# A fused decoder layer: the last cross-attention product as three rounded products, x loaded into the residual's tile, the context loaded in two parts, another order

### Which function is being tuned?

```python
h  = layernorm(x)
x  = x + softmax16heads(h @ Wq.T / sqrt(D), h @ Wk.T, h @ Wv.T) @ Wff.T + bff      # self-attention
h  = layernorm(x)
kp, vp, qp = ctx @ Wk.T, ctx @ Wv.T + bv, h @ Wq.T + bq
x  = x + softmax(qp @ kp.T / sqrt(D)) @ vp @ Wo.T + bo                             # cross-attention, one head
h  = layernorm(x)
scores = (h @ q_proj.T @ router.T) @ rk.T / sqrt(48) + mask                        # 2048 slots
out = x + h + gate * (softmax(top8(scores)) @ aux_values[top8])                    # gate from variance and a small MLP
```

### What was edited?

m2 and u are kept as a rounded part and the rest, and the product of the two runs as three rounded products; u's rest is subtracted by VectorE, in a step of its own that drains the bank. The tile xr is gone: x is loaded into x1 once the previous batch has left it, and the bias is added there. These two are now steps of a stream R that stand behind the last product in the list. The context load is issued as partitions 0 to 111 and 112 to 124. ORDER and LAST are new, and the scratch for GpSimd's DMA descriptors is halved.

```diff
 ORDER = (
...
-    ("A", "score", 0), ("F", "norm", 0), ("A", "share", 0), ("X", "query", 0), ("A", "qk", 1), ("A", "qk", 2),
-    ("N", "norm", 0), ("F", "turn", 0), ("G", "sum", 1), ("A", "prob", 0), ("X", "score", 0), ("A", "score", 1),
-    ("G", "sum", 2), ("G", "sum", 3), ("F", "route", 0), ("X", "score", 1), ("A", "share", 1), ("N", "spread", 0),
-    ("A", "qk", 3), ("A", "mix", 0), ("X", "prob", 0), ("A", "prob", 1), ("X", "prob", 1), ("F", "learn", 0),
-    ("A", "score", 2), ("A", "share", 2), ("X", "mix", 0), ("F", "score", 0), ("A", "mix", 1), ("A", "prob", 2),
-    ("G", "sum", 4), ("G", "sum", 5), ("F", "score", 1), ("A", "score", 3), ("F", "top", 0), ("X", "mix", 1),
-    ("G", "sum", 6), ("F", "score", 2), ("A", "share", 3), ("X", "out", 0), ("A", "mix", 2), ("A", "prob", 3),
-    ("G", "sum", 7), ("F", "score", 3), ("A", "mix", 3), ("N", "center", 0), ("X", "out", 1), ("F", "top", 1),
+    ("A", "score", 0), ("G", "sum", 1), ("A", "share", 0), ("X", "query", 0), ("F", "norm", 0), ("A", "prob", 0),
+    ("A", "qk", 1), ("G", "sum", 2), ("G", "sum", 3), ("A", "qk", 2), ("F", "turn", 0), ("X", "score", 0),
+    ("A", "score", 1), ("N", "norm", 0), ("F", "route", 0), ("X", "score", 1), ("F", "learn", 0), ("A", "share", 1),
+    ("A", "mix", 0), ("F", "score", 0), ("A", "qk", 3), ("X", "prob", 0), ("G", "sum", 4), ("A", "prob", 1),
+    ("F", "score", 1), ("X", "prob", 1), ("A", "score", 2), ("G", "sum", 5), ("A", "share", 2), ("F", "top", 0),
+    ("X", "mix", 0), ("A", "mix", 1), ("X", "mix", 1), ("G", "sum", 6), ("A", "prob", 2), ("F", "score", 2),
+    ("A", "score", 3), ("N", "spread", 0), ("G", "sum", 7), ("A", "share", 3), ("X", "out", 0), ("X", "out", 1),
+    ("R", "load", 0), ("A", "mix", 2), ("A", "prob", 3), ("R", "bias", 0), ("F", "score", 3), ("A", "mix", 3),
+    ("N", "center", 0), ("F", "top", 1),
 )
...
-        m1, m2 = sb("m1", [P, C * D]), sb("m2", [P, C * D])
+        m1 = sb("m1", [P, C * D])
+        m2_at = (nc.sbuf_base + 31) // 32 * 32
+        m2 = (sb("m2_hi", [P, C, D], F32R), sb("m2_lo", [P, C, D], F32R))
...
-        xr = sb("xr", [R, T, D])
...
+        xnxT_at = (nc.sbuf_base + 31) // 32 * 32
         xnxT = sb("xnxT", [P, C, S])
-        uT = xnxT
+        gT_at = (nc.sbuf_base + 31) // 32 * 32
         gT = sb("gT", [P, C, S])
+        uT = (nc.alloc_sbuf_tensor_at("uT_hi", [P, C, S], F32R, offset=xnxT_at),
+              nc.alloc_sbuf_tensor_at("uT_lo", [P, C, S], F32R, offset=gT_at))
...
+            def load_ctx(b):
+                src = row(ctx, b).rearrange("(p j) d -> p j d", j=KC)
+                for part in (slice(0, R), slice(R, KP)):
+                    sp.dma_start(cxv[part], src[part]).then_inc(ctx_loaded, 16)
...
             def next_xr(b, _):
-                if isinstance(b, int) and b == B - 1:
+                if isinstance(b, int) and b == 0:
                     return
-                wait_drained(sp, "X", FILL["X", "enter", 0] + 1, b)
-                sp.dma_start(xr[:, :, :], tiles(row(x, b + 1))).then_inc(xr_loaded, 16)
+                wait_drained(sp, "X", FILL["X", "out", T - 1], b - 1)
+                sp.dma_start(x1[:, :, :], tiles(row(x, b))).then_inc(xr_loaded, 16)
...
-            def bias_x(b, k):
-                if k == 0:
-                    pool.wait_ge(xr_loaded, 16 * (b + 1))
-                    apart(pool)
-                    pool.dma_start(xr[:, :, :], bff[:, :].unsqueeze(1).to_broadcast([R, T, D]), accum_op=ALU.add)\
-                        .then_inc(xr_biased, 16)
+            def bias_x(b, _):
+                pool.wait_ge(xr_loaded, 16 * (b + 1))
+                apart(pool)
+                pool.dma_start(x1[:, :, :], bff[:, :].unsqueeze(1).to_broadcast([R, T, D]), accum_op=ALU.add)\
+                    .then_inc(xr_biased, 16)
...
             def x_mixed(b, part):
                 j = FILL["X", "mix", part]
-                copy_out("X", j, b, uT[:, 2 * part:2 * part + 2, :], chunks("X", j))
+                wait_full(act, "X", j, b)
+                nc.scalar.copy(uT[0][:, 2 * part:2 * part + 2, :], chunks("X", j)).then_inc(uT_hi, 1)
...
             def x_enter(b, _):
                 dve.wait_ge(xr_biased, 16 * (b + 1))
                 for t in range(T):
-                    wait_drained(dve, "X", FILL["X", "out", t], b - 1)
-                for t in range(T):
                     j = FILL["X", "enter", 0] + t
                     wait_full(dve, "X", j, b)
-                    nc.vector.tensor_tensor(x1[:, t, :], bank("X", j)[0:R, :], xr[:, t, :], ALU.add)\
+                    nc.vector.tensor_tensor(x1[:, t, :], bank("X", j)[0:R, :], x1[:, t, :], ALU.add)\
                         .then_inc(drained["X"][j % banks["X"]], 1)
...
+            def u_lo(b, part):
+                j = FILL["X", "mix", part]
+                dve.wait_ge(uT_hi, 2 * b + part + 1)
+                lo(uT[1][:, 2 * part:2 * part + 2, :], bank("X", j)[:, 0:2 * S].rearrange("p (c s) -> p c s", c=2),
+                   uT[0][:, 2 * part:2 * part + 2, :]).then_inc(drained["X"][j % banks["X"]], 1)
...
-                filled("X", job, product(bank("X", job)[0:R, :],
-                                         [(uT[:, c, t * R:(t + 1) * R], m2v[:, c, :]) for c in range(C)]))
+                filled("X", job, product3(bank("X", job)[0:R, :], [(both(uT, ALL, c, slice(t * R, (t + 1) * R)), both(m2, ALL, c, ALL))
+                                                                   for c in range(C)]))
...
-    nc = bacc.Bacc("TRN2", target_bir_lowering=False, num_devices=1, dynamic_dma_scratch_size=8192)
+    nc = bacc.Bacc("TRN2", target_bir_lowering=False, num_devices=1, dynamic_dma_scratch_size=4096)
```

More of the change, by code:

```diff
@@ L150, in build @@
         wffT = sb("wffT", [P, C, D])
-        m1, m2 = sb("m1", [P, C * D]), sb("m2", [P, C * D])
+        m1 = sb("m1", [P, C * D])
+        m2_at = (nc.sbuf_base + 31) // 32 * 32
+        m2 = (sb("m2_hi", [P, C, D], F32R), sb("m2_lo", [P, C, D], F32R))
+        over_m2 = nc.alloc_sbuf_tensor_at("over_m2", [P, 2 * C, D], F32, offset=m2_at)
         rkS = sb("rkS", [RS, N], F32R)
@@ L246, in build @@
         summed, agg_stored = sem("summed"), sem("agg_stored")
-        xT_hi, qk_hi, rq_hi = sem("xT_hi"), sem("qk_hi"), sem("rq_hi")
+        xT_hi, qk_hi, rq_hi, uT_hi, m2_hi = (sem(f"{n}_hi") for n in ("xT", "qk", "rq", "uT", "m2"))
         small_loaded, mask_loaded = sem("small_loaded"), sem("mask_loaded")
@@ L304, in iteration @@
             def iteration(i):
-                batch = {"N": i + 1, "A": i, "X": i - 1, "F": i - 2, "G": i - 3, "W": 0}
+                batch = {"N": i + 1, "A": i, "R": i, "X": i - 1, "F": i - 2, "G": i - 3, "W": 0}
                 for s, name, arg in with_setup() if isinstance(i, int) and i == 0 else ORDER:
@@ L343, in build @@
         xwk, xwv, xwq, woT = (weight(a) for a in (cx, m1, sc, big))
-        staged = [weight(a) for a in (cx, m1, m2)]
+        staged = [weight(cx), weight(m1), over_m2[:, 0:C, :]]
         rk32 = wffT[0:RS, :, :].rearrange("p c d -> p (c d)")
@@ L349, in build @@
         over_d = oT[:, 0, 0:P]
-        bv_rows = uT[:, :, 0:R]
-        m1v, m2v = weight(m1), weight(m2)
+        bv_rows = xnxT[:, :, 0:R]
+        m1v = weight(m1)
         CENTERED = 3
@@ L370, in build @@
         late = [over[0:R, T * n:T * n + T, :] for n in range(12)]
-        late += [xa[:, :, :], va[:, :, :, :].rearrange("p t h d -> p t (h d)"), *halves(wffT), xr[:, :, :]]
+        late += [xa[:, :, :], va[:, :, :, :].rearrange("p t h d -> p t (h d)"), *halves(wffT)]
         late += [*halves(weight(m1)), rows_of(big), rows_of(big[:, T * D:]), rows_of(cx), rows_of(cx[:, T * D:]),
-                 rows_of(cx[:, 2 * T * D:]), *halves(weight(m2)), x1[:, :, :]]
+                 rows_of(cx[:, 2 * T * D:])]
+        late += [over_m2[0:R, T * n:T * n + T, :] for n in range(4)] + [x1[:, :, :]]
         LATE = len(late)
@@ L414, in _ @@
             small(gbc[:, :], gate_bias.partition_broadcast(R))
-            sp.dma_start(xr[:, :, :], tiles(row(x, 0))).then_inc(xr_loaded, 16)
+            sp.dma_start(x1[:, :, :], tiles(row(x, 0))).then_inc(xr_loaded, 16)
             def after_split(_, n):
@@ L439, in first_ctx @@
                 sp.wait_ge(setup_drained, FILLED)
-                sp.dma_start(cxv, row(ctx, 0).rearrange("(p j) d -> p j d", j=KC)).then_inc(ctx_loaded, 16)
+                load_ctx(0)
             def next_cxT(b, t):
@@ L451, in next_ctx @@
                 wait_full(sp, "X", FILL["X", "mix", 1], b)
-                sp.dma_start(cxv, row(ctx, b + 1).rearrange("(p j) d -> p j d", j=KC)).then_inc(ctx_loaded, 16)
+                load_ctx(b + 1)
             def store_moments(b, _):
@@ L500, in load_agg @@
                     wait_full(sp, "A", FILL["A", "mix", NB - 1], B - 1)
-                elif k < 17:
+                elif k < 16:
                     wait_drained(sp, "X", FILL["X", "enter", 0] + 1, B - 1)
-                elif k < 19:
+                elif k < 18:
```

(21 more changed lines are left out.)

### What did one profiled run look like?

How to read it: one execution, slowest core, us unless ns; L and a number is a source line. 1 busy time by engine, 2 the same in 40 slices (tenths; PEclk the granted TensorE clock), 3 DMA queues, 4 the chain that set the end, 5 groups by cost and what they waited for, 6 DMA issues and landing times.

```text
span 2862.7 us, 55334 instructions
## 1 busy us (share of the span) xinstructions
PE 2639.3 (92%) x18578; PEld 2019.0 (71%) x18578; DVE 2069.2 (72%) x4010; ACT 1436.4 (50%) x4246; POOL 706.7 (25%) x652
## 2 busy tenths in 40 slices
PE   6899999999999999999999999999999999999830
PEld 3577777777777777777887777778777777787610
DVE  4446777777777777777777877777777777777641
ACT  2345554455555444555555545555545455555343
POOL 0001222222222222222222222222222222222244
PEclk8899999999999999999999999999999999999965
DMA  5223444444444444444444444454444454533799
GB/s 172 80 71 85 114 124 124 100 137 133 125 122 117 127 107 117 134 132 130 116 119 130 107 117 133 129 134 114 119 132 102 121 134 128 133 105 107 198 238 176
DMA packets 131875, 360.91 MB, mean 126 GB/s; under 512 B 21233, under 2 KB 25841, under 8 KB 123601
## 3 DMA queue, kind: packets, MB, share of 16 engines
q1 hardware_dynamic: 67826, 198.76, 24.8%
q0 software_dynamic: 64000, 161.52, 23.5%
HBM read 287.70 MB, written 43.15 MB: 116 GB/s over the span
## 4 chain that ended last, share of the span: by engine, by line
PE 71%; DVE 10%; issue 8%; ACT 5%; DMA 2%; POOL 1%; SPq 1%; DVEq 1%; another core or an unknown queue 0%; POOLq 0%; ACTq 0%
PE psX L1043 34%; PE psA L1043 13%; PE psA L1052 7%; PE psF L1043 6%; PE psA L1109 5%; PE psA L1132 4%; ACT pa L628 3%; PE psX L1052 3%; DVE nmax L846 2%; ACT paT L591 1%; DMA vg<-in_L_ffn_aux_values,idx 1%; DVE stats_F L759 1%; DVE nx L786 1%; DVE stats_F L812 1%; DVE qk_lo L824 1%
## 5 line engine op out<-in xcount | busy, mean ns | idle before, releaser
L564 POOL DMA_INDIRECT vg<-in_L_ffn_aux_values,idx x512 | 511.4, 999 | 1264.9 <-DVE agg L944 912.5
L628 ACT ACTIVATE pa<-psA,nmax 112x224 f32<-112x224 f32 x1024 | 443.6, 449 | 222.0 <-issue 117.7
L846 DVE TENSOR_REDUCE nmax<-psA 112x4 f32<-112x896 f32 x256 | 267.1, 1085 | 156.1 <-PE psA L1109 156.0
L944 DVE SCALAR_TENSOR_TENSOR agg<-vg,wt,agg 112x512 f32<-112x512 f32 x420 | 314.8, 749 | 85.2 <-DMA vg<-in_L_ffn_aux_values,idx 69.8
L1043 PE MATMUL psX<-big,gT 128*112 128x375 f32 x1024 | 333.4, 478 | 1.3 <-ACT nx L664 1.0
L1043 PE MATMUL psX<-pT,cx 125*128 125x224 f32 x1536 | 307.5, 357 | 0.0
L1043 PEld LDWEIGHTS psX<-pT,cx 125*128 125x128 f32 x1536 | 285.5, 190 | 7.7 <-issue 0.3
L861 DVE TENSOR_TENSOR pa<-pa,rsum 112x896 f32<-112x896 f32 x256 | 279.6, 1092 | 8.8
L1043 PEld LDWEIGHTS psX<-big,gT 128*112 128x112 f32 x1024 | 177.4, 176 | 127.1 <-ACT nx L664 1.2
L1043 PE MATMUL psX<-m,xnxT 128*112 128x512 f32 x512 | 235.6, 603 | 33.7 <-ACT xnxT L591 33.7
L591 ACT COPY paT<-psA 112x448 f32<-112x448 f32 x512 | 242.4, 543 | 37.4 <-PE psA L1052 32.6
(11 more groups left out here) (203 smaller groups left out, 5661.8 us busy)
## 6 DMA issues: line engine op xcount, KB each, us to landing
big<-in_ctx_t SPq DMA_DIRECT2D x32, 1500.0 KB, 9.0
cx<-in_ctx SPq DMA_DIRECT2D x32, 1500.0 KB
xa<-in_x SPq DMA_DIRECT2D x64, 224.0 KB
centered<-in_x_t SPq DMA_DIRECT2D x32, 448.0 KB, 7.0
xr<-in_x SPq DMA_DIRECT2D x32, 448.0 KB, 3.6
xr<-bff POOLq DMA_DIRECT2D x32, 448.0 KB, 9.3
x<-cb POOLq DMA_DIRECT2D x32, 448.0 KB
out<-x SPq DMA_DIRECT2D x32, 448.0 KB
```

The source lines that it names most:

```text
L564: pool.indirect_dma_start(vg[:, c % SLOTS, k, :], None, aux_values, bass.IndirectOffsetOnAxis(ap=idx[:, t, n:n + 1], axis=0))\
L628: last = nc.scalar.activation(pa[:, t, h, :], psA[0:R, h, t * S:(t + 1) * S], ACT.Exp, bias=nmax[:, k % 2, h, t:t + 1], accum_out=rsum[:, ...
L846: nc.vector.tensor_reduce(nmax[:, k % 2, h:h + 2, :], psA[0:R, h:h + 2, 0:T * S].rearrange("p h (t s) -> p h t s", t=T), AX_X, ALU.max, ne ...
L944: last = nc.vector.scalar_tensor_tensor(dst, vg[:, c % SLOTS, k, :], w, dst, ALU.mult, ALU.add)
```

### How fast was the old version?

| | |
|---|---|
| time, median of 3 runs | 2859.32 us (2856.71 to 2865.3) |
| profiled execution, its own time | 2864.72 us |
| span of its trace | 2862.7 us |
| TensorE products busy | 2639.3 us, 92% |
| TensorE weight loads busy | 2019.0 us, 71% |
| VectorE busy | 2069.2 us, 72% |
| ScalarE busy | 1436.4 us, 50% |
| GpSimd busy | 706.7 us, 25% |
| granted TensorE clock, mean | 0.968 |
| chain that ended last | TensorE 71%, VectorE 10%, issue 8%, ScalarE 5%, DMA 2% |

### Faster or slower?

Run time went up by 5.5%.

| | before | changed |
|---|---|---|
| time, median | 2859.69 us (2856.71 to 2865.3) | 3017.43 us (3010.36 to 3027.08) |
| span of the profiled execution | 2862.7 us | 3019.9 us |
| granted TensorE clock, mean | 0.968 | 0.938 |
| TensorE products busy | 2639.3 us | 2687.1 us |
| VectorE busy | 2069.2 us | 2099.9 us |

The ratio is 1.0551, with a 95% interval from 1.0535 to 1.0567: the changed kernel is slower by about 158 us. No engine does 158 us more work. The loss shows in TensorE's waits. These are the lines of after that answer to the earlier trace rows (total us, times, longest us).

What follows compares the result with a forecast made beforehand. TensorE, busy 92% of the span, was taken to bound the kernel. The terms -46 - 34 + 62 gave -18 us, and with some 6 us allowed for shortened waits the forecast was 2835 us, range 2785 to 2890.

Steps and rivals of the forecast that it cites:

- The product saves 1.4 us per batch, 46 us in 32: Last cross-attention product: twelve rounded products take 2.8 us per tile instead of 3.5, saving 46 us in 32 batches.
- The new order takes away most of the 34.3 us waited for u: Before the last cross-attention product: other products now stand between it and the mix, saving 34 us of TensorE's wait.
- x1, loaded only once the previous batch has left it, costs 62 us: Batch boundary: late load and bias lose 1.3 us per batch, plus 0.7 where enter follows oT's copy; 62 us in 31.
- The wait of the self-attention's output product for the copy of its input oT: Where enter directly follows the copy of oT: 0.7 us more lost per batch, counted within the 62 us.
- Some 6 us for waits that the new order shortens: TensorE's waits elsewhere in the new order: an allowance of some 6 us saved, beyond the summed terms.
- The strongest slower case, 2910 us: Bias into x1 still takes 9.3 us: 100 us more, a quarter absorbed, about 2910 us; slower had chance 0.28.

### Why was the prediction wrong?

Forecast: 2835 us, somewhat faster than 2859. Measured: 3017 us. **The main cause is two new waits of TensorE in nearly every turn of the loop, 69.6 us in all for qk_lo (the late x1) and 70.5 us for rqS (the router's drain, read by the last step of its small MLP, which the new order sets too early), and the fall of the granted clock to 1.2 GHz behind most of them, which costs about another 90 us.** With x back in a tile of its own and that last step, learn, moved further back, rounded product and the rest of the order kept, the clock stays at 1.00 in the loop and the kernel takes 2841.3 us, ratio 0.9949 [0.9932, 0.9966] to the kernel before. That kernel has no room for the rest of m2 and leaves it out of the result, with as many products of the same shapes, so it shows where the time went and is no kernel to use. Step by step:

- *The product saves 1.4 us per batch, 46 us in 32.* Nearly right (0.7 us for each of 64 tiles make 45): two tiles went from 7.04 to 5.75 us of TensorE's time, 1.3 us less, and with the clock at 1.00 in both loops TensorE's busy time per turn went from 80.08 to 79.04 us. But with this product alone, in the old order, the kernel took 2902.18 us against 2859.04: TensorE's wait for u grew from 34.3 to 82.0 us, as the rounding copy ended late on ScalarE and the extra subtraction then stood behind a search on VectorE, and the clock was low for 2.84 us per turn.
- *The new order takes away most of the 34.3 us waited for u, the input of that product.* Right: 1.4 us are left.
- *x1, loaded only once the previous batch has left it, costs 62 us.* The mechanism was right, sizes were off. In one batch of the changed kernel's trace the drain took 2.6 us (3 forecast), the load 3.9 (3.6), the bias 7.7 (7.4 in the median of 30 batches), where 6 was estimated; from the first add to the end of qk_lo's subtraction 6.9 (7), and TensorE got there after 18.9 us (18.4). A chain just longer than what covers it turns all of its error into waiting: 1.7 us more on the bias did most to make 2.3 us per batch of the 1.3 forecast. While the bias landed, four gathers and a load of the next batch's centered x ran beside it, and the 16 DMA engines were busy for 86% of that time. Where x has its own tile and the bias starts behind the gathers, it took 6.2. The Trainium skill, "DMA: Bandwidth & Descriptors", section "SWDGE vs HWDGE vs iDMA", says that descriptors made by GpSimd's software and by hardware go into different queues of each DMA engine, which serves them in turn. The trace agrees in so far as the bias was slower beside other transfers (7.4 against 6.2 us in the median); no run here parts the load, which is issued by hardware, from the gathers, which GpSimd issues as it does the bias. The wait of the self-attention's output product for the copy of its input oT, forecast at 0.7 us, was some 0.54 in each batch, 17.1 in all.
- *"Some 6 us for waits that the new order shortens."* This step failed outright. The new order made a wait, the 70.5 us for rqS, which the sum has at nothing and for which the prediction names no row: the learn step of the router now stands right behind the cross-attention's second score. rqS hangs on ScalarE's queue: eight exponentials of the self-attention, the router's casts and a table load of 1.28 us stand ahead of the gelu that it waits for, and these start late because the signal of the self-attention's score products came 2.9 us after their end instead of 0.1. With two sums and their four gathers moved out of that place the signal was back at 0.1 us and this wait disappeared; but the same time then went into VectorE's wait for the gathered rows and TensorE's for the probabilities behind it (68.3 us), and the kernel took 3034.27.
- *The clock.* It isn't in the sum at all. In the kernel before, waits of at most 1.2 us left it at 1.00 through the loop. In the changed one TensorE stood still for 1.6 to 3.3 us, mostly some 2.3, about twice a turn, and after most of these stops, not all, a stretch at 1.2 GHz began, 28 in 18 turns: 22 of 3.4 us and six of 6.8, together 6.45 us per turn. Against the kernel without the two waits TensorE is busy 2.87 us longer per turn (81.91 against 79.04), about 90 us in 31 turns; half of 6.45 is 3.2. The Trainium skill, "TensorE: Matmul & The Clock Gate", section "HAM oscillation — how this bites in real kernels", prices such a stretch at half its length and warns of loops that pay it in every iteration; the trace agrees nearly, 2.87 us for 6.45.
- *The strongest slower case, 2910 us, was a bias of 9.3 us.* It named the right transfer, but not the second wait and not the clock, and so the range of 2785 to 2890 was far too narrow.

The sum per turn of what was measured, with the kernel without the two waits as the measure of the work: 1.0 us less work, 3.65 more idle, 2.9 of half speed, 5.5 in all, which is the loss of 5.49 in the mean of 18 turns from the middle of the loop. Taking away one of the two waits brings less than half of it: with x in its own tile alone the kernel took 2963.84 us, as the remaining wait alone had 6.83 us of low clock behind it per turn.

What stays open: why the score signals lag while GpSimd issues gathers; and what the context load in two parts, the order of the drain and the halved descriptor scratch do by themselves, as none was tried alone. All three are still in the kernel of 2841.3 us (the drain's order with the learn steps moved), so none of them is the loss. Nor was the late bias tried in its place without the gathers beside it.

### What carries over to other kernels?

When a list of steps is reordered, follow every consumer in the new list, the small ones too, back through its engine's queue to what it waits for; the saving is the last thing to count. A buffer that is shared saves memory and joins two chains: if the joined chain is only a microsecond longer than the work that covers it, each microsecond of error in it is paid once per turn. And price a new stop of a busy TensorE, like the ones of some 2.3 us here, with the slower products behind it, and remove such stops all together: with the late x1 gone alone, the stop for rqS that was left kept the clock low for as long as both did.

### What did the runs show of the hardware?

- The signal of the second group of the self-attention's score products, which use 32 rows of the array, came 2.8 to 2.9 us after the end that the profile models when gathers were being issued on GpSimd, and 0.1 us after it with the gathers moved elsewhere. In 18 turns of the changed kernel the 54 groups that ended while a gather was being issued were signalled 0.84 to 2.98 us after their end, the 18 others within 0.11. A gather that had begun only 0.06 us before the end, as in the kernel before, did no harm in the median (0.11 us). Which part of the chip holds the signal back is not known from these runs.
- Two kernels with a different number of long stops per turn, two and one, had about the same low-clock time, 6.45 and 6.83 us: behind the single stop each of 18 low stretches lasted 6.8 us, behind the two 22 of 28 lasted 3.4 and six 6.8.
- Shorter stops brought the low clock too, but not each time: with x in its own tile and the learn step moved behind the fourth query-key product, TensorE stopped once a turn for 1.7 to 1.8 us, and the clock fell around 9 of 18 such stops. In the kernel before, with stops of at most 1.2 us in the loop, it never fell there.
